# The first two slots of the second attention run four maxima each instead of five, and two later slots run five instead of four

## The chip, the cores and the metric

The kernel runs on one Trainium2 chip, on all 8 cores, each of which computes 2 of the 16 sequences with the same program on its own data; the cores don't exchange anything. The metric is the device time of the slowest core, in microseconds (us), as the median of several executions.

## What is computed

x has 16 sequences of 512 tokens by 128. Two layers of one shape follow each other: attention and a gated feed-forward part, both on the normed x, added to x.

```python
xn = layernorm(x)
x = x + attention0(xn) + ffn0(xn)        # 16 heads, causal; silu(xn Wg) * (xn Wu) Wd, hidden 384
xn = layernorm(x)
x = x + attention1(xn) + experts(xn)     # below; 8 experts, the two best by a router, hidden 256

# attention1: 16 heads of width 8; the keys are the same for all heads and sequences
q = rotate(xn @ Wq.T);  v = xn @ Wv.T
sim = q @ k_pos.T * scale                # k_pos: a table of the position alone
out = softmax(sim) @ v                   # no mask: each row over all 512 keys
out = out @ Wo.T + bo
```

## The kernel before

The second attention (class `Attention1`) works on groups of four heads, one head in each strip of 32 partitions: 4 groups for each of 2 sequences, `GROUPS` = 8. A group has four **slots**, one for each head, so there are 32 slots; I call them slot 0 to slot 31. Per group it does this:

- **maxima** (`MAXIMA` = 16 for each group, 128 in all, numbered through): a softmax needs the maximum of each row before its exponentials. For each head and each quarter of the queries TensorE computes 512 scores a row into one of two PSUM banks (`max_scores`, L1651), and VectorE takes the row maxima, negated (`maxima`, L1882). Since there are two banks, TensorE may write maximum n only when VectorE has taken n-2.
- **packing** (`pack_maxima`, L1900 and L1902): the maxima of a head or of a pair of heads are written as two fp16 halves beside the queries, by VectorE for the groups 0 to 3 and by GpSimd for later ones. They are then turned so that the score matmul subtracts them: for group 0 head by head and for group 1 pair by pair on TensorE (`turn_max`, L1622) with a copy on ScalarE (L1807), from group 2 on (`MOVED_FROM`) by DMA transposes that SyncE issues (`move_maxima`, L1925).
- **scores and exponentials**: TensorE computes the scores of a slot's head, keys by queries, in two halves of two matmuls (`scores`, L1668); ScalarE takes the exponentials (`exponentials`, L1835).
- **weighing**: TensorE weighs the values with the group before's probabilities, a quarter of the keys in each slot (`weigh_values`, L1681).

The maxima run ahead of the scores. `AHEAD` = 7 of them are computed before slot 0, beside the last feed-forward work; `STEPS[k]` says how many slot k runs, and slots past the table run four. `due` turns this into numbers, `quarters` spreads a slot's maxima over four places in it. The order of each engine is written out by hand in `tensor`, `scalar`, `vector` and `gpsimd`. TensorE's order in a slot of groups 0 and 1 (`bunched`) is:

```
the group 0 turn | 1st maximum | the slot's use | 2nd | scores, half 0 | 3rd | scores, half 1 | 4th, 5th | the next pair's turn | weighing
```

The "use" is a piece of other work in a spare PSUM bank (`PLAN`): in slots 0 to 3 the turn of that head's maxima, in slot 3 also the projection of the values, in slot 6 the turn of the second sequence's normed x (L710), in slot 7 its query projection (L1613), in slot 8 the router (L1425). In slot 3 the turn of pair (1,0) comes last of all. Pair (g,h) is half h of group g.

VectorE's order in such a slot is: the first and second maximum, then the use (in slot 6 `low_half`, L720, which writes xT_lo and waits for TensorE's turn and ScalarE's copy), then the rest. `PACK_HEADS` names the maxima of group 0 behind each of which a head is packed (head s needs maxima 4s to 4s+3). From group 1 on a pair is packed behind its last maximum: pair (1,0) behind 23, (1,1) behind 31, (2,0) behind 39, (2,1) behind 47. `NORM_FROM` is the maximum behind which the steps of the second layer's norm begin, one step for each maximum: the statistics (L634), their aggregation (L640), the variance (L643) and the first value of its root (L645), which GpSimd refines and applies.

Two things of the first layer reach into slots 1 and 2. In slot 1 (`DOWN`) TensorE runs the feed-forward part's down projection in four pieces. In slot 2 (`NORM`) VectorE adds its result to x (L1238), and TensorE keeps itself busy with six small matmuls, three times in slot 2 and three in slot 3 (`stay_warm`, L1790); the first six wait for that addition.

In slot 7 the query projection is copied (L1807) and GpSimd rotates the second sequence's queries in seven instructions (L2019 to L2034, two of them L2032 and L2034) and then, in `copy_strips`, copies them beside the maxima. SyncE issues, in this order: the transpose of pair (2,0), that of pair (2,1), four transposes of the rotated queries, and then those of the later pairs. Scores of group 2's second pair, in slot 10, wait for the transpose of pair (2,1).

Of the kernel before, what the change touches and what calls it, by code (L numbers as in the profile page):

```python
# [88 lines left out]
def wait(eng, sem, value):  # L89

    if value > 0:
        eng.wait_ge(sem, value)
# [1170 lines left out]
class Beside:  # L1263
# [11 lines left out]
    DOWN, QUERIES = (9, 0), (12, 1)  # L1275
# [122 lines left out]
class Routing:  # L1398
# [6 lines left out]
    PER_CHOICE = 13  # L1405
    STEPS = 2 * PER_CHOICE + 1

# [31 lines left out]
    def vector(self, dve, step):  # L1439
# [9 lines left out]
        wait(dve, chain, step)  # L1449
        if step == self.STEPS - 1:  # L1450

# [46 lines left out]
class Attention1:  # L1498
# [18 lines left out]


    AHEAD = 7
    STEPS = (5, 5, 5, 5, 5, 5, 4, 4, 4, 4, 4, 4, 4, 4, 4, 4)  # L1520


    DOWN, NORM, NORM_FROM, NORM_AFTER_EACH = (0, 1), (0, 2), 22, 1


    PACK_HEADS = (4, 8, 12, 18)
    LAST = GROUPS - 1
    MOVED_FROM, QUERIES_BEFORE = 2, 3
    ROUTING = (4, 0)
# [58 lines left out]
    def due(self, group, s):  # L1588

        step = GH * group + s  # L1590
        first = self.AHEAD + sum(self.STEPS[:step]) + GH * max(0, step - len(self.STEPS))
        count = self.STEPS[step] if step < len(self.STEPS) else GH
        return range(min(first, GROUPS * MAXIMA), min(first + count, GROUPS * MAXIMA))
# [357 lines left out]
    def vector_maxima(self, dve, due):  # L1951
        for n in due:
            self.maxima(dve, n)
            group, k = divmod(n, MAXIMA)
            if n in self.PACK_HEADS:
                s = self.PACK_HEADS.index(n)
                self.pack_maxima(dve, 0, slice(s, s + 1), s + 1)
# [3 lines left out]
            for step in range((n - self.NORM_FROM) * self.NORM_AFTER_EACH,  # L1961
                              (n + 1 - self.NORM_FROM) * self.NORM_AFTER_EACH):
                if 0 <= step < Norm.ROOT:
                    self.c.norm1.step(dve, 1, step, [self.c.ffn0.added], 1)
            if 0 <= n - self.routing_from < Routing.STEPS:
                self.routing.vector(dve, n - self.routing_from)
# [148 lines left out]
```

## Time and profile before

| what | value |
|---|---|
| time, median of 3 runs | 378.57 us (377.79 to 379.33) |
| the profiled execution's own time | 379.78 us |
| its span, first to last instruction, slowest core (core 1) | 378.0 us |
| spans of the other cores | 374.2 to 375.8 us |
| busy share of the span, TensorE | 94% |
| VectorE, ScalarE, GpSimd | 69%, 72%, 55% |

The profile is of one execution, and its rows are of core 1. A row of the timeline gives start, duration (of the merged instructions from the first's start to the last's end), engine, line, operation, what it writes and reads, and a count; in brackets stands how long the engine had been idle before and what ended that. Matmuls overlap, so a row's duration is longer than the step to the next one. PE is TensorE, DVE VectorE, ACT ScalarE, POOL GpSimd and SP SyncE. The second attention's slot 0 starts at about 192 us.

### The profile page before, as it was taken

The numbers are of one execution on the slowest core, as the hardware profiler recorded it, in microseconds if no ns is written. First come the engines' busy times: TensorE is split into PE (matmuls) and PEld (weight loads), VectorE is DVE, ScalarE is ACT, GpSimd is POOL, SyncE is SP. The second block draws the span as 40 slices with busy tenths as digits, with TensorE's granted clock in tenths as the row PEclk, the third lists the DMA queues.
The fourth block names the chain that finished last, engine by engine and source line by source line (L and its number), as shares of the span: only waits on it lengthen the run. The fifth ranks groups of instructions, "written<-read, shape, count | busy, mean of one in ns | idle before, by whom it ended". The sixth has DMA issues, their size and how long they took to land.

```text
span 378.0 us, 8200 instructions; the slowest of 8 cores (374.2 to 378.0 us)
## 1 busy us (share of the span) xinstructions
PE 353.6 (94%) x2802; PEld 201.3 (53%) x2802; DVE 261.8 (69%) x722; ACT 273.3 (72%) x626; POOL 207.0 (55%) x316
## 2 busy tenths in 40 slices
PE   6879999999999999998978998999999999999995
PEld 6536666566666666666635433223324236666663
DVE  1687666665664767665597988889998416666665
ACT  2489999898897998998745675666775765566562
POOL 5569878888899585689380436230000005656551
PEclk9899999999999999999999999999999999999999
DMA  4856554444444343234000002211111000001000
GB/s 57 197 168 141 130 133 117 127 118 124 103 113 111 77 110 81 60 85 97 3 1 2 2 14 30 56 29 16 29 16 29 16 0 2 1 2 29 2 1 29
DMA packets 26138, 23.20 MB, mean 61 GB/s; under 512 B 13680, under 2 KB 20080, under 8 KB 26096
## 3 DMA queue, kind: packets, MB, share of 16 engines
q1 hardware_dynamic: 25952, 22.40, 24.7%
q10 hardware_dynamic: 144, 0.26, 0.8%
q8 instruction: 23, 0.38, 0.4%
q14 instruction: 19, 0.16, 0.1%
HBM read 7.71 MB, written 0.52 MB: 22 GB/s over the span
## 4 chain that ended last, share of the span: by engine, by line
PE 68%; DVE 14%; ACT 9%; DMA 4%; issue 2%; POOL 2%; SPq 0%; DVEq 0%; ACTq 0%
PE psum L1155 11%; PE psum L879 8%; PE psum L891 8%; PE psum L1681 6%; DVE at_neg_max L1882 6%; PE psum L1651 6%; PE psum L1166 5%; PE psum L860 5%; PE psum L1668 4%; ACT at_probT L981 4%; ACT at_prob L970 3%; PE psum L826 3%; PE psum L840 3%; DMA at_qmT<-packed_max 3%; PE psum L904 2%
## 5 line engine op out<-in xcount | busy, mean ns | idle before, releaser
L1882 DVE TENSOR_REDUCE at_neg_max<-psum 128x1 f32<-128x512 f32 x128 | 83.1, 685 | 13.0 <-PE psum L1651 12.7
L1835 ACT ACTIVATE at_probT<-psum 128x1024 f32<-128x1024 f32 x64 | 63.0, 1022 | 30.7 <-PE psum L1668 30.4
L1054 DVE CUSTOM_DVE_ANT_0 psum<-psum,causal 128x512 f32<-128x512 f32 (+3 forms) x128 | 59.0, 523 | 31.4 <-PE psum L860 31.4
L1068 POOL TENSOR_SCALAR at_prob<-at_prob,at_inv_total 128x128 f32<-128x128 f32 (+1 forms) x124 | 63.6, 532 | 28.8 <-DVE at_inv_total L1061 28.8
L970 ACT ACTIVATE at_prob<-psum,at_neg_max 128x512 f32<-128x512 f32 (+3 forms) x128 | 66.8, 545 | 11.3 <-DVE at_neg_max L1054 11.3
L1222 POOL TENSOR_TENSOR hidden_lo<-product,hidden_hi 128x512 f16<-128x512 f32 x33 | 37.6, 1156 | 38.3 <-ACT hidden_hi L1211 38.0
L1651 PE MATMUL psum<-keys,qT 128*128 128x512 f16 x128 | 45.3, 383 | 5.5 <-DVE at_neg_max L1882 4.1
L981 ACT ACTIVATE at_probT<-psum 128x512 f32<-128x512 f32 (+3 forms) x128 | 45.7, 455 | 0.5
L879 PE MATMUL psum<-ident,at_prob 128*128 128x128 f32 x320 | 41.2, 276 | 2.4 <-POOL at_prob L1068 2.4
L860 PE MATMUL psum<-at_key,at_query 128*128 128x128 f16 (+7 forms) x256 | 40.8, 299 | 0.3 <-ACT at_prob L970 0.2
L1668 PE MATMUL psum<-at_qmT,keys 128*128 128x512 f16 x128 | 37.8, 380 | 2.0 <-DMA at_qmT<-packed_max 1.4
L891 PE MATMUL psum<-at_probT,at_val 128*64 128x512 f32 (+3 forms) x256 | 38.0, 439 | 1.2 <-ACT at_probT L981 0.9
L879 PEld LDWEIGHTS psum<-ident,at_prob 128*128 128x128 f32 x320 | 34.4, 141 | 5.5 <-POOL at_prob L1068 2.9
L1651 PEld LDWEIGHTS psum<-keys,qT 128*128 128x128 f16 x128 | 11.3, 96 | 45.5 <-DVE at_neg_max L1882 36.7
L1229 DVE TENSOR_TENSOR product<-act_gate,psum 128x512 f32<-128x512 f32 x35 | 24.1, 687 | 13.9 <-PE psum L1155 8.9
L1681 PE MATMUL psum<-at_probT,val 128*32 128x512 f32 x256 | 33.5, 603 | 0.0
L1192 ACT ACTIVATE act_gate<-psum 128x512 f32<-128x512 f32 x32 | 19.1, 597 | 18.4 <-PE psum L1155 18.3
L860 PEld LDWEIGHTS psum<-at_key,at_query 128*128 128x128 f16 (+1 forms) x256 | 21.6, 98 | 17.6 <-ACT at_prob L970 1.1
L891 PEld LDWEIGHTS psum<-at_probT,at_val 128*64 128x64 f32 x256 | 17.0, 136 | 23.0 <-issue 17.1
L970 ACT ACTIVATION_READ_ACCUMULATOR at_prob<-psum,at_neg_max 128x1 f32 x128 | 28.3, 221 | 0.0
L1900 POOL CAST packed_max<-at_neg_max 128x8 f16<-128x8 f32 x8 | 1.8, 220 | 42.0 <-DVE at_neg_max L1882 42.0
L1211 ACT ACTIVATE hidden_hi<-product 128x512 f16<-128x512 f32 x32 | 20.1, 627 | 6.1 <-DVE product L1229 6.1
(239 smaller groups left out, 774.7 us busy)
## 6 DMA issues: line engine op xcount, KB each, us to landing
at_key<-at_halves SPq DMA_DIRECT2D x60, 128.0 KB, 2.4
at_query<-at_halves SPq DMA_DIRECT2D x60, 64.0 KB, 2.0
loaded_moe<-in_moe SPq DMA_DIRECT2D x4, 512.0 KB, 4.4
loaded_moe_down<-in_moe_down SPq DMA_DIRECT2D x2, 512.0 KB, 3.8
keys<-in_keys SPq DMA_DIRECT2D x4, 256.0 KB, 3.3
loaded_qk<-in_qk SPq DMA_DIRECT2D x3, 256.0 KB, 10.7
loaded_v<-in_v SPq DMA_DIRECT2D x1, 512.0 KB, 5.4
loaded_w<-in_w SPq DMA_DIRECT2D x1, 512.0 KB, 10.7
```

Of the source, the lines that this page charges most:

```text
L860: mm = pe.matmul(self.place[i], query[:, i * P:(i + 1) * P], key[:, 0:(i + 1) * P], start=n == 0, stop=n == len(products) - 1)
L879: mm = pe.transpose(bank[:, at + (i - kb) * P:at + (i - kb + 1) * P], self.prob[j][i][:, kb * P:(kb + 1) * P], self.c.ident[:, :])
L891: mm = pe.matmul(self.mix_bank[j * DQ:(j + 1) * DQ, kb * P:SEQ], self.val[:, kb, j * DQ:(j + 1) * DQ], self.probT[j][kb][:, :], start=kb = ...
L970: op = act.activation(self.prob[j][i][:, :], self.place[i], ACT.Exp, bias=self.neg_max[j][:, i:i + 1], scale=-1.0, accum_out=self.total[j] ...
L981: op = act.activation(self.probT[j][kb][:, :], bank[:, at:at + SEQ - kb * P], ACT.Copy)
L1054: op = dve.tensor_tensor_reduce(out=self.place[i], in0=self.place[i], in1=mask, scale=-1.0, scalar=-MASKED, op0=ALU.add, op1=ALU.min, accu ...
L1068: op = eng.tensor_scalar(prob, prob, self.inv_total[j][:, i:i + 1], 1.0, ALU.mult, ALU.mult)
L1651: pe.matmul(self.max_bank[n % 2], self.qT[b][:, g, t * P:(t + 1) * P], self.c.keys[:, s, 0, :], start=True, stop=True).then_inc(self.max_s ...
L1668: mm = pe.matmul(self.s_bank[half][:, n * SEQ:(n + 1) * SEQ], self.c.keys[:, s, 1, key * P:(key + 1) * P], queries[:, :], start=True, stop ...
L1681: mm = pe.matmul(self.y_bank[s * STRIP:(s + 1) * STRIP, :], self.val[:, key, g * GH + s, :], self.probT[group % 2][:, s, key, :], start=ke ...
L1835: act.activation(self.probT[group % 2][:, s, 2 * half:2 * half + 2, :].rearrange("p k t -> p (k t)"), self.s_bank[half], ACT.Exp, scale=RO ...
L1882: dve.tensor_reduce(self.neg_max[group % 2][:, t, s:s + 1], self.max_bank[n % 2], AX_X, ALU.max, negate=True).then_inc(self.max_done, 1)
```

## The change

`STEPS` starts with 4, 4 and then six 5s, where it started with six 5s. Both have six 5s, so from slot 8 on every number is the same; slots 0 and 1 run four maxima, slots 6 and 7 five. Ahead of the scores by 13 maxima the kernel is after slot 7 instead of after slot 5. `NORM_FROM` goes from 22 to 19, and the fourth head is packed behind maximum 16 instead of 18.

```diff
--- before.py
+++ after.py
@@ -1517,13 +1517,13 @@
 
 
     AHEAD = 7
-    STEPS = (5, 5, 5, 5, 5, 5, 4, 4, 4, 4, 4, 4, 4, 4, 4, 4)
-
-
-    DOWN, NORM, NORM_FROM, NORM_AFTER_EACH = (0, 1), (0, 2), 22, 1
-
-
-    PACK_HEADS = (4, 8, 12, 18)
+    STEPS = (4, 4, 5, 5, 5, 5, 5, 5, 4, 4, 4, 4, 4, 4, 4, 4)
+
+
+    DOWN, NORM, NORM_FROM, NORM_AFTER_EACH = (0, 1), (0, 2), 19, 1
+
+
+    PACK_HEADS = (4, 8, 12, 16)
     LAST = GROUPS - 1
     MOVED_FROM, QUERIES_BEFORE = 2, 3
     ROUTING = (4, 0)
```

On VectorE, slots 1 to 3, from the maxima ahead of the fourth head's packing (the first CAST) over the addition L1238 to the norm's steps, before:

```order
L1882 TENSOR_REDUCE at_neg_max<-psum 128x1 x6
L1900 CAST packed_max<-at_neg_max 128x4
L1902 TENSOR_TENSOR packed_max<-at_neg_max,packed_max 128x4
L1238 TENSOR_TENSOR x<-psum,x 128x512
L1882 TENSOR_REDUCE at_neg_max<-psum 128x1 x4
L634 BN_STATS norm_stats<-x 128x6 x4
L1882 TENSOR_REDUCE at_neg_max<-psum 128x1
L1900 CAST packed_max<-at_neg_max 128x4x2
L1902 TENSOR_TENSOR packed_max<-at_neg_max,packed_max 128x4x2
```

and now:

```order
L1882 TENSOR_REDUCE at_neg_max<-psum 128x1 x4
L1900 CAST packed_max<-at_neg_max 128x4
L1902 TENSOR_TENSOR packed_max<-at_neg_max,packed_max 128x4
L1238 TENSOR_TENSOR x<-psum,x 128x512
L1882 TENSOR_REDUCE at_neg_max<-psum 128x1 x3
L634 BN_STATS norm_stats<-x 128x6 x4
L1882 TENSOR_REDUCE at_neg_max<-psum 128x1
L640 BN_AGGR norm_moments<-norm_stats 128x2 x4
L1882 TENSOR_REDUCE at_neg_max<-psum 128x1
L643 TENSOR_SCALAR norm_var<-norm_moments 128x4
L1882 TENSOR_REDUCE at_neg_max<-psum 128x1
L645 TENSOR_SCALAR norm_rstd<-norm_var 128x4
```

The addition stands two maxima earlier, behind four and no longer behind six, and the norm's statistics come one maximum closer behind it. Behind the last row now come one more maximum, 23, and the packing of pair (1,0): four maxima behind the statistics, where it stood one behind them.

On VectorE, slots 4 to 7, from the maxima ahead of pair (1,1)'s packing to pair (2,0)'s, before:

```order
L1882 TENSOR_REDUCE at_neg_max<-psum 128x1 x6
L1900 CAST packed_max<-at_neg_max 128x4x2
L1902 TENSOR_TENSOR packed_max<-at_neg_max,packed_max 128x4x2
L1882 TENSOR_REDUCE at_neg_max<-psum 128x1 x7
L720 TENSOR_TENSOR xT_lo<-psum,xT_hi 128x512
L1882 TENSOR_REDUCE at_neg_max<-psum 128x1
L1900 CAST packed_max<-at_neg_max 128x4x2
L1902 TENSOR_TENSOR packed_max<-at_neg_max,packed_max 128x4x2
```

and now:

```order
L1882 TENSOR_REDUCE at_neg_max<-psum 128x1 x8
L1900 CAST packed_max<-at_neg_max 128x4x2
L1902 TENSOR_TENSOR packed_max<-at_neg_max,packed_max 128x4x2
L1882 TENSOR_REDUCE at_neg_max<-psum 128x1 x5
L720 TENSOR_TENSOR xT_lo<-psum,xT_hi 128x512
L1882 TENSOR_REDUCE at_neg_max<-psum 128x1 x3
L1900 CAST packed_max<-at_neg_max 128x4x2
L1902 TENSOR_TENSOR packed_max<-at_neg_max,packed_max 128x4x2
```

Behind the packing of pair (1,1) five maxima stand ahead of xT_lo where there were seven, and three behind it where there was one. That packing follows eight maxima in one row instead of six.

On TensorE, slot 6, from its first half of scores to the first maximum of slot 7:

```order
 L1651 MATMUL psum<-keys,qT 128x512
 L1668 MATMUL psum<-at_qmT_0,keys 128x512 x2
-L1651 MATMUL psum<-keys,qT 128x512
+L1651 MATMUL psum<-keys,qT 128x512 x2
 L1681 MATMUL psum<-at_probT,val 32x512 x4
 L1651 MATMUL psum<-keys,qT 128x512
```

The last place of maxima in slot 6, ahead of the weighing of values, has two instead of one; slot 7 changes in the same way. In slots 0 and 1 the last place has one instead of two.

## Rows read from the trace of the kernel before

**Rows 1.** The page's chain that ended last, share of the span by engine.

```profile
PE 68%; DVE 14%; ACT 9%; DMA 4%; issue 2%; POOL 2%; SPq 0%; DVEq 0%; ACTq 0%
```

**Rows 2.** Chain of waits, slot 6: start us, us, what.

```profile
221.28 0.43 PE psum L1668 x2
221.72 0.22 PE psum L1651
...
222.58 1.00 PE psum L1681 x8
```

**Rows 3.** Timeline, VectorE: start us, us, instruction xcount [idle before <-what ended it].

```profile
193.07 1.88 DVE L1882 TENSOR_REDUCE at_neg_max<-psum 128x1 f32<-128x512 f32 x3
...
196.59 2.47 DVE L1882 TENSOR_REDUCE at_neg_max<-psum 128x1 f32<-128x512 f32 x4
...
204.40 0.69 DVE L1238 TENSOR_TENSOR x<-psum,x 128x512 f32<-128x512 f32 x1
205.91 0.69 DVE L1882 TENSOR_REDUCE at_neg_max<-psum 128x1 f32<-128x512 f32 x1 [0.82 <-PE psum L1651]
```

**Rows 4.** Timeline, TensorE, the same stretch.

```profile
197.32 0.39 PE L1651 MATMUL psum<-keys,qT 128*128 128x512 f16 x1 [1.16 <-DVE at_neg_max L1882]
...
205.14 0.51 PE L1790 MATMUL psum<-identb 128*128 128x128 bf16 x6 [1.14 <-DVE x L1238]
205.49 0.38 PE L1651 MATMUL psum<-keys,qT 128*128 128x512 f16 x1
```

**Rows 5.** Timeline, VectorE, slot 3.

```profile
208.69 0.86 DVE L634 BATCH_NORM_STATS2 norm_stats<-x 128x6 f32<-128x128 f32 x4
209.47 0.69 DVE L1882 TENSOR_REDUCE at_neg_max<-psum 128x1 f32<-128x512 f32 x1
210.19 0.19 DVE L1900 CAST packed_max<-at_neg_max 128x8 f16<-128x8 f32 x1
210.41 0.20 DVE L1902 TENSOR_TENSOR packed_max<-at_neg_max,packed_max 128x8 f16<-128x8 f32 x1
210.50 0.37 DVE L640 BATCH_NORM_AGGREGATE norm_moments<-norm_stats 128x2 f32<-128x6 f32 x4
```

**Rows 6.** Timeline, TensorE, slots 3 to 8.

```profile
212.21 0.38 PE L1622 MATMUL psum<-ident,packed_max 128*128 128x128 f16 x4
...
218.58 0.39 PE L1651 MATMUL psum<-keys,qT 128*128 128x512 f16 x1 [0.16 <-DVE at_neg_max L1882]
...
223.51 0.39 PE L1651 MATMUL psum<-keys,qT 128*128 128x512 f16 x1
...
227.01 0.39 PE L1651 MATMUL psum<-keys,qT 128*128 128x512 f16 x1
```

**Rows 7.** Timeline, VectorE, slots 4 to 6.

```profile
216.12 0.19 DVE L1900 CAST packed_max<-at_neg_max 128x8 f16<-128x8 f32 x1
...
216.64 3.11 DVE L1882 TENSOR_REDUCE at_neg_max<-psum 128x1 f32<-128x512 f32 x5
220.67 1.34 DVE L1882 TENSOR_REDUCE at_neg_max<-psum 128x1 f32<-128x512 f32 x2 [0.92 <-PE psum L1651]
221.93 0.68 DVE L720 TENSOR_TENSOR xT_lo<-psum,xT_hi 128x512 f16<-128x512 f32 x1
```

**Rows 8.** Timeline, VectorE, slot 8.

```profile
230.08 0.34 DVE L1900 CAST packed_max<-at_neg_max 128x8 f16<-128x8 f32 x1
230.45 1.20 DVE L1902 TENSOR_TENSOR packed_max<-at_neg_max,packed_max 128x8 f16<-128x8 f32 x1
```

**Rows 9.** Timeline, GpSimd, the same stretch.

```profile
230.33 1.27 POOL L2032 TENSOR_TENSOR rotated<-rotated,crossed 128x512 f32<-128x512 f32 x1
231.67 1.15 POOL L2034 TENSOR_TENSOR packed<-rotated,packed 128x512 f16<-128x512 f32 x1
```

**Rows 10.** Chain of waits, slot 9.

```profile
231.72 4.13 DMA at_qmT<-packed_max
```

**Rows 11.** Timeline, TensorE, slot 10.

```profile
235.90 0.61 PE L1668 MATMUL psum<-at_qmT,keys 128*128 128x512 f16 x2 [0.95 <-DMA at_qmT<-packed_max]
```

## The prediction, made before the changed kernel ran

> **What bounds it now.** I read the page's chain first: over the span it runs mostly through TensorE [rows 1]. I then read the chain of waits of the second attention, 183 to 245 us, for TensorE's steps [rows 2]: a maximum costs it 0.22 us, a half of a head's scores (two matmuls) 0.43, a slot's weighing of values 1.00. Last come the timelines of both engines. Three constants follow. VectorE's maxima follow each other every 0.60 us (three in 1.88 us, the last one's own 0.68 included) [rows 3]. VectorE starts a maximum 0.42 us after TensorE started it (205.49 to 205.91) [rows 3, 4]. TensorE may start maximum n once VectorE has finished n-2, which is 0.73 to 0.74 us after n-2 started (196.59 to 197.32) [rows 3, 4]. I number the slots 0 to 31 (four to a group) and the maxima 0 to 127.
>
> Up to the stay-warm matmuls of slot 2 VectorE binds: they wait for its addition L1238, ahead of which stand all maxima up to 18 and the fourth packing; they start 0.74 us after L1238 does (204.40 to 205.14) [rows 3, 4]. From slot 6 TensorE binds: VectorE waits for it 0.92 us at maximum 37 [rows 7]. At slot 10 TensorE waits for the DMA that turns the last half of group 2's maxima: 4.13 us from issue to landing [rows 10], idle 0.95 [rows 11].
>
> **The change, step by step.** From slot 8 on both orders are the same and maximum 45 is the first of slot 8 in both, so the effect is the shift with which slot 8 starts, changed by what sits between it and the DMA. I replay slots 0 to 8 with the constants, each instruction starting at the last of: its place on its engine, its input, its free bank.
>
> (a) *Slots 0 and 1, four maxima instead of five.* Two maxima leave the queue ahead of L1238 and of the warm matmuls: 2 x 0.60 = 1.20 us. Replayed: TensorE turns head 1 as soon as it is packed (196.14), is held by VectorE at maximum 11 (197.32, where it is held now as well [rows 4]), runs maxima 13 and 14 at 199.69 and 200.34; VectorE runs 16 at 202.31, packs head 3 from 202.91, adds at 203.19. The warm matmuls start at 203.93 instead of 205.14: **-1.21**. Packing head 3 behind 16 is what allows this: it needs maxima 12 to 15 only, and behind 18 it would come after L1238, but before the turn at 206.03 in either place; by itself it costs nothing.
>
> (b) *Norm from maximum 19.* The statistics (four, 0.86 us) [rows 5] stand behind 19 instead of 22; the same work earlier. GpSimd's newton steps start at least 1.2 us earlier and the norm's turn in slot 6 isn't waited for now, so this gives nothing and costs nothing.
>
> (c) *Pair (1,0), end of slot 3.* Its last maximum, 23, was the second of slot 3 (209.47, packed from 210.19) [rows 5] and the turn at 212.21 [rows 6] came well behind it. Now 23 is the fourth: TensorE 209.81, VectorE 210.23, packed by about 211.37, so the turn starts at 211.42 where the shift would give 211.00. That is 0.42 us lost: **-0.79**.
>
> (d) *Pair (1,1), slot 5.* It was packed between slots 4 and 5 (216.12), before VectorE's next input (216.64) [rows 7]. Now maximum 31 is second in slot 5, so the packing (cast 0.72 us behind its maximum's start, the next instruction 0.31 behind the cast [rows 5]) delays 32 to 217.46. TensorE's 34, last of the slot, waits for it: 217.46 + 0.74 = 218.20. The old last one was 218.58 [rows 6]: **-0.38**.
>
> (e) *Slot 6, five maxima instead of four.* One more costs TensorE 0.22. The half xT_lo (L720, a place of 0.60) stood behind 38, the slot's second, with the fourth, 40, needing only 38 [rows 7]. Now it stands behind 36, and the fifth, 39, needs 37, which is behind L720: VectorE runs 36 at 220.95, L720 at 221.55, 37 at 222.15, so 39 starts at 222.89, where TensorE would be ready at 222.03. A wait of 0.86 appears. Slot 7 starts at 223.51 - 0.38 + 0.22 + 0.86 = 224.21: **+0.70** [rows 6].
>
> (f) *Slot 7, five instead of four.* 0.22 again, and the fifth, 44, waits 0.29 for 42 (VectorE 226.17; TensorE 226.91, ready at 226.62). Slot 8 starts at 228.23 instead of 227.01 [rows 6]: with rounding **+1.22**.
>
> (g) *Packing pair (2,1) in slot 8.* Its cast moves from 230.08 to 231.30. Each of its two instructions ends now as one of GpSimd's rotation does: the second takes 1.20 us, till 231.65, beside L2032, till 231.60 [rows 8, 9]; without such a neighbour it is 0.20 [rows 5], so this has a price already. The rotation hangs on the query projection in slot 7 and moves by +0.70: L2032 runs 231.03 to 232.30, the next, L2034, starts 0.07 later. The cast falls into L2032 and ends at 232.35. The second starts 0.03 later, in a tie with L2034. If it gets through, the packing ends at about 232.6, **+0.95**; if it is held, at 232.37 + 1.15 + 0.04 = 233.56, +1.9. If (e) and (f) are over 0.27 us too long, the cast goes ahead of L2032, the second is held by L2032 as now, and it ends at 232.35: +0.70.
>
> For this the Trainium skill (SBUF — State Buffer, "Who interferes with whom") has a rule: a VectorE instruction with two SBUF inputs, or in a two-port mode, and a GpSimd instruction that reads SBUF take a shared port pair for their whole length, in order of issue. The 1.20 us beside 0.20 agrees. By its letter the tie goes to L2034, by 0.01 us of my replay, and the sum would be +1.9 instead of +0.95; that case is the second rival.
>
> (h) *Behind it.* The DMA is issued when the packing ends, and SyncE issues the queries' transposes right behind it as now, so I keep 4.13 us; TensorE is idle 0.95 ahead of it and is carried along. GpSimd's strips and all later waits start from that landing. Nothing later has slack that takes up a shift: TensorE reaches the end in the chain.
>
> Sum: -1.21 + 0.42 + 0.41 + 1.08 + 0.52 = +1.22 at slot 8, -0.27 at the packing, **+0.95 us**. The profiled execution took 379.78 us with a span of 378.0 (1.78 around it) and would take 380.7; the median of the three runs is 1.21 lower, 378.57, and gives 379.5. A difference below 0.5% (1.9 us) is about what a measurement of this kernel can't tell from none.
>
> Bounds: the least is (a) alone with TensorE's two extra maxima (-1.21 + 0.44 = -0.77); the most is slot 8's shift with the lost tie and 0.3 more if GpSimd's small newton steps, which now run beside pair (1,0)'s packing, hold it: +2.2. That 0.3 is an estimate: twice the 0.15 by which the cast beside L2028 is longer than the one in slot 3 (0.34, 0.19) [rows 5, 8]. No row shows that collision; I take nothing for it, since the small steps leave gaps in which a cast fits.
>
> **Rivals.** *The gain stays* (chance 0.10): VectorE gets to 37 and 42 early enough, the waits of (c) to (f) don't form, and what is left is -0.77 us, 377.8. For it: VectorE has 0.92 us idle in slot 6 now [rows 7]. Against it: that idle lies ahead of the slot's first maximum, and the wait forms behind L720, inside the slot.
> *The lost tie* (0.36), on the slower side: L2034 starts first and VectorE's second packing instruction stands through its 1.15 us [rows 9]; the DMA, slot 10 and the end move by +1.9 us, 380.5 (+0.5%). It decides by the start of that instruction: behind L2034's, it loses. For it: GpSimd follows at 0.07 us behind its predecessor, VectorE at 0.08. Against: one hundredth isn't more than the replay can tell.
> *The lead isn't what the numbers say* (under 0.01): the order shows five maxima in slots 6 and 7 and none moved from slot 8 on.
>
> **How the numbers follow.** My forecast, +0.70 to +0.95 us with the waits of (c) to (f) formed, has 0.50 and gives 379.5; the lost tie 0.36; the gain kept 0.10; 0.04 is left for things unseen. Range: from 378.3, which leaves out most of the kept gain, to 381.0, which takes in the lost tie and a scatter of half a microsecond. Faster by over 0.5% needs a case that I don't have: 0.03. Slower by over 0.5% is half the lost tie, which lands on the bound, and a part of the rest: 0.23. Within 0.5%: 0.74.
>
> **What would show it.** The warm matmuls of slot 2 some 1.2 us closer to the start of the second attention; the turn of pair (1,0) waiting for packing; TensorE idle for VectorE some 0.9 us ahead of maximum 39, and a little ahead of 44; slot 8 starting 24.3 us behind the warm matmuls instead of 21.9; the second packing instruction of pair (2,1) short, or 1.2 us beside L2034. If TensorE isn't idle in slot 6, (e) is wrong and with it the sign.

## The result and the profile after

The changed kernel takes 379.39 us (median of 16 runs) where the kernel before takes 378.13 (16 runs beside it): a ratio of 1.0034, 95% interval 1.0021 to 1.0047, or +1.26 us. That lies inside the range of the forecast and on the side of its sign, within 0.5% of no change. The forecast shift was +0.95 us. The ratio goes by 15 of the 16 runs: in one, of 404.52 us, the cores of one die ran long at a lower granted clock.

The profiled execution took 380.23 us, with these spans (four of the eight cores, then the dies):

```profile
core 1: 375.3 us, clock 1.000
core 4: 375.3 us, clock 0.998
core 5: 378.4 us, clock 0.993
core 6: 377.3 us, clock 1.000
...
die 0 (median of its cores): 375.7 us, clock 1.000
die 1 (median of its cores): 376.9 us, clock 0.999
```

The page is of core 5, and so are the rows below. Core 5 enters the second attention earlier than core 1 of the kernel before did: maximum 11 starts on TensorE at 194.67 where it was 197.32 [rows 4], so 2.65 us are taken off every row of before. What answers to the chain by engine [rows 1]:

```profile
PE 69%; DVE 14%; ACT 9%; DMA 3%; issue 2%; POOL 2%; SPq 0%; DVEq 0%; ACTq 0%
```

TensorE's timeline after, slots 1 to 10; it answers to [rows 4, 6, 11]:

```profile
194.67 0.39 PE L1651 MATMUL psum<-keys,qT 128*128 128x512 f16 x1 [0.79 <-DVE at_neg_max L1882]
...
201.29 0.51 PE L1790 MATMUL psum<-identb 128*128 128x128 bf16 x6 [1.10 <-DVE x L1238]
...
208.81 0.40 PE L1622 MATMUL psum<-ident,packed_max 128*128 128x128 f16 x4 [0.72 <-DVE packed_max L1902]
...
215.62 0.39 PE L1651 MATMUL psum<-keys,qT 128*128 128x512 f16 x1 [0.52 <-DVE at_neg_max L1882]
...
220.31 0.39 PE L1651 MATMUL psum<-keys,qT 128*128 128x512 f16 x1 [0.69 <-DVE at_neg_max L1882]
220.63 1.06 PE L1681 MATMUL psum<-at_probT,val 128*32 128x512 f32 x8
221.62 0.39 PE L1651 MATMUL psum<-keys,qT 128*128 128x512 f16 x1
...
225.65 0.39 PE L1651 MATMUL psum<-keys,qT 128*128 128x512 f16 x1
...
235.25 0.61 PE L1668 MATMUL psum<-at_qmT,keys 128*128 128x512 f16 x2 [1.99 <-DMA at_qmT<-packed_max]
...
236.79 1.94 PE L1681 MATMUL psum<-at_probT,val 128*32 128x512 f32 x8
```

VectorE's timeline after, slots 2 to 8; it answers to [rows 3, 5, 7, 8]:

```profile
200.55 0.69 DVE L1238 TENSOR_TENSOR x<-psum,x 128x512 f32<-128x512 f32 x1
...
208.31 0.22 DVE L1900 CAST packed_max<-at_neg_max 128x8 f16<-128x8 f32 x1
208.56 0.19 DVE L1902 TENSOR_TENSOR packed_max<-at_neg_max,packed_max 128x8 f16<-128x8 f32 x1
...
217.71 1.34 DVE L1882 TENSOR_REDUCE at_neg_max<-psum 128x1 f32<-128x512 f32 x2 [0.95 <-PE psum L1651]
218.97 0.68 DVE L720 TENSOR_TENSOR xT_lo<-psum,xT_hi 128x512 f16<-128x512 f32 x1
219.57 1.88 DVE L1882 TENSOR_REDUCE at_neg_max<-psum 128x1 f32<-128x512 f32 x3
...
228.72 1.01 DVE L1900 CAST packed_max<-at_neg_max 128x8 f16<-128x8 f32 x1
229.77 0.20 DVE L1902 TENSOR_TENSOR packed_max<-at_neg_max,packed_max 128x8 f16<-128x8 f32 x1
```

GpSimd's rotation after, answering to [rows 9]:

```profile
228.42 1.27 POOL L2032 TENSOR_TENSOR rotated<-rotated,crossed 128x512 f32<-128x512 f32 x1
229.77 1.19 POOL L2034 TENSOR_TENSOR packed<-rotated,packed 128x512 f16<-128x512 f32 x1
```

The replay beside what was measured, with 2.65 us off before's rows:

| place | before - 2.65 | after | measured | replay |
|---|---|---|---|---|
| (a) warm matmuls, slot 2 | 202.49 | 201.29 | -1.20 | -1.21 |
| (c) turn of pair (1,0) | 209.56 | 208.81 | -0.75 | -0.79 |
| (d) last maximum of slot 5, 34 | 215.93 | 215.62 | -0.31 | -0.38 |
| (e) slot 7 starts | 220.86 | 221.62 | +0.76 | +0.70 |
| (f) slot 8 starts | 224.36 | 225.65 | +1.29 | +1.22 |
| (g) pair (2,1) is packed | 229.00 | 229.97 | +0.97 | +0.95 |

Each row is within 0.07 us. The wait of maximum 39 stands in VectorE's rows as foreseen: 36, xT_lo, 37, one each 0.60 us, and TensorE idle 0.69 ahead of 220.31. (The prediction's 0.86 counts from where TensorE's step of 0.22 us would have led; the profile's 0.69 counts from the end of the matmul before it, which takes 0.38.) The cast of pair (2,1) stands 1.01 us beside L2032 (ends 229.73, L2032 229.69), and the second instruction starts together with L2034 and takes 0.20: the tie was won. All eight cores agree on that.

To compare cores I count from a point that the change leaves alone, VectorE's start of maximum 9. Times from there, lowest / median / highest of the eight cores:

| | before | after |
|---|---|---|
| slot 8's first maximum, VectorE | 30.85 in all | 32.14 in all |
| pair (2,1)'s transpose, issue to landing | 3.94 / 3.99 / 4.13 | 3.96 / 4.10 / 5.17 |
| slot 10's scores | 39.11 / 39.17 / 39.31 | 40.09 / 40.25 / 41.31 |
| end of the span | 181.1 / 181.2 / 181.6 | 182.1 / 182.4 / 184.5 |

Up to the packing all cores agree; behind it they differ. Here is core 5 behind the packing, in the chain of waits:

```profile
230.04 5.17 DMA at_qmT<-packed_max
235.21 0.05 issue
235.25 0.61 PE psum L1668 x2
...
236.86 1.87 PE psum L1681 x8
```

and in windows of 2 us (the column before the last two is TensorE's granted clock):

```profile
236.00:238.00 2.00, 2.00 (x12) 0.31 (x10) 1.76 (x3) 1.90 (x2) 2.00 (x1) 0.61 0.58 114
238.00:240.00 2.00, 2.00 (x8) 0.43 (x4) 1.01 (x4) 0.00 (x0) 0.08 (x1) 0.53 0.20 41
```

The landing took 5.17 us where before's took 4.13 [rows 10], TensorE was idle 1.99 us, and from 236.46 its granted clock was 1.2 GHz, half the full level, for 3.41 us: the weighing took 1.94 us and not 1.06. From slot 10 on core 5 is 2.0 us later than in before, from slot 12 on 3.1 us. The replay has no such step. So two questions were left for experiments: do the waits of (a) to (g) come from what I say, and what sets the landing at 4 to 5 us, when other transposes of the same shape land in 2.5?

### The profile page after: what moved, and what is told of

Same layout as the page of the kernel before. It is cut to its first block, busy times and chain, and to the rows that moved or that the text cites. A ratio compares the mean times of both kernels' runs of the same rounds, so it can differ in the third digit from the quotient of the medians.

```text
span 378.4 us, 8200 instructions; the slowest of 8 cores (375.2 to 378.4 us)
## 1 busy us (share of the span) xinstructions
PE 353.7 (93%) x2802; PEld 200.7 (53%) x2802; DVE 261.7 (69%) x722; ACT 273.2 (72%) x626; POOL 207.1 (55%) x316
## 4 chain that ended last, share of the span: by engine, by line
PE 69%; DVE 14%; ACT 9%; DMA 3%; issue 2%; POOL 2%; SPq 0%; DVEq 0%; ACTq 0%
PE psum L1155 11%; PE psum L879 8%; PE psum L891 8%; PE psum L1681 7%; PE psum L1651 6%; DVE at_neg_max L1882 6%; PE psum L1166 5%; PE psum L860 5%; PE psum L1668 4%; ACT at_probT L981 4%; ACT at_prob L970 3%; PE psum L826 3%; PE psum L840 3%; PE psum L904 2%; DMA at_qmT<-packed_max 2%
## 5 line engine op out<-in xcount | busy, mean ns | idle before, releaser
L1681 PE MATMUL psum<-at_probT,val 128*32 128x512 f32 x256 | 34.3, 618 | 0.0
```

The lines of the kernel that those rows point to most:

```text
L1681: mm = pe.matmul(self.y_bank[s * STRIP:(s + 1) * STRIP, :], self.val[:, key, g * GH + s, :], self.probT[group % 2][:, s, key, :], start=ke ...
```

## The experiments

Each was timed in five rounds beside the kernel before. Its median was 378.13 us beside the changed kernel and 378.24 to 379.39 beside the experiments, so two kernels are compared by their ratios to it. "Changed" is the changed kernel, whose own ratio is 1.0034. Times from maximum 9's start on, as above.

**1. The norm's steps back.** Changed, with

```diff
-    DOWN, NORM, NORM_FROM, NORM_AFTER_EACH = (0, 1), (0, 2), 19, 1
+    DOWN, NORM, NORM_FROM, NORM_AFTER_EACH = (0, 1), (0, 2), 22, 1
```

> The changed kernel, but the norm's steps begin behind maximum 22 as before. My theory counts from VectorE's start of maximum 9, a common mark: the first maximum of slot 8 (45) stands at 30.85 us before and 32.13 in the changed kernel. Here the statistics (0.78 us of VectorE) come behind 22 and so ahead of 23, the last maximum of pair (1,0): 23 starts about 0.4 us later, the turn of that pair 0.4 later, maximum 45 at 32.5 to 32.8, and the time is 0.4 to 0.6 us above the changed kernel's. Rival: the norm's place is free in both directions, and the time is the changed kernel's within 0.2 us.

Measured: 380.51 us, ratio 1.003 (1.0014 to 1.0046). Maximum 23 starts 0.40 us later than in the changed kernel, slot 8 at 32.60 (+0.46), the packing ends at 36.49 (+0.46), slot 10 at 40.58 / 41.00 / 41.76. The loss is there, step by step, but in the time it can't be told from the changed kernel.

**2. The small parts alone.** Before, with `NORM_FROM` 19 and `PACK_HEADS` (4, 8, 12, 16), `STEPS` untouched.

> The kernel before with only the two small parts of the change: fourth head packed behind 16, norm from 19, with the old STEPS. Theory: both are free, since the statistics and pair (1,0)'s packing have slack in the old order (the turn at the end of slot 3 waits for ScalarE): maximum 45 at 30.85 us behind maximum 9 within 0.1, the time that of the kernel before within 0.3 us. Rival: the norm's earlier place delays maximum 20 by 0.4 us and TensorE with it, and the time is 0.4 us above.

Measured: ratio 1.0006 (0.9989 to 1.0022). The warm matmuls start 0.12 us earlier, slot 8 0.13 (30.72), the packing ends at 34.93: as good as nothing, with a gain of 0.12 us that the prediction's (a) and (b) put at nothing. Its packing is earlier than before's, and yet slot 10 starts at 39.09 / 39.87 / 40.51. The landing took up to 5.46 us, and four cores (0, 2, 5, 6) had the clock at 1.2 GHz for 3.41 us behind it. A window of core 0:

```profile
236.00:238.00 2.00, 2.00 (x9) 0.56 (x11) 0.84 (x2) 1.54 (x2) 1.96 (x1) 0.50 0.55 106
```

So what core 5 showed doesn't come from the lead's move: a kernel with the old `STEPS` has it too.

**3. Half the change.** Before, with one slot of four:

```diff
-    STEPS = (5, 5, 5, 5, 5, 5, 4, 4, 4, 4, 4, 4, 4, 4, 4, 4)
+    STEPS = (4, 5, 5, 5, 5, 5, 5, 4, 4, 4, 4, 4, 4, 4, 4, 4)
```

and `NORM_FROM` 20, `PACK_HEADS` (4, 8, 12, 17).

> Half the change: only slot 0 runs four maxima and only slot 6 takes one more (STEPS 4, 5, 5, 5, 5, 5, 5, 4), the fourth head packed behind 17, norm from 20. Theory: the warm matmuls of slot 2 come 0.6 us earlier (7.95 behind maximum 9, where it is 8.55 before and 7.35 changed), but slot 6 has the full wait behind xT_lo (about 0.9 us less what the smaller gain leaves), so maximum 45 stands at 31.6 to 31.8 and the packing of pair (2,1) ends at 35.9 to 36.0: the time is 0.8 to 1.0 us above before, nearly the whole loss for half the change. Rival: loss in proportion to the maxima moved, 0.5 us.

Measured: ratio 1.0032 (1.0015 to 1.0049). The warm matmuls at 7.88 are half-way (8.55, 7.35), slot 8 at 31.82 is three quarters of the way, and the packing at 36.02 is all of it, since in both it hangs on L2032's end (228.77 + 1.26 us in core 0, where the packing's second instruction ends at 228.88 + 1.20; in the changed kernel the cast ends there and 0.20 us more follow).

**4. xT_lo behind maximum 37.** Changed, with `low_half` between the last two groups of slot 6's maxima and no longer in its old place ahead of them (that part of the edit isn't shown):

```diff
-                self.vector_maxima(dve, due[2] + due[3])
+                self.vector_maxima(dve, due[2])
+                if "norm" in self.uses(b, (g, s)):
+                    self.c.norm1.low_half(dve, b + 1, self.spare_emptied)
+                self.vector_maxima(dve, due[3])
```

> The changed kernel, with VectorE's xT_lo in slot 6 placed behind the third maximum of the slot (37) instead of behind the second (36). Theory: TensorE's wait for 37 ahead of maximum 39 (0.69 us by the profile's count, 0.86 against the step it would take) shrinks to about 0.3, so slots 7 and 8 start 0.5 to 0.6 us earlier, GpSimd's rotation and the packing of pair (2,1) move together, and the time is 0.5 us below the changed kernel's. Rival: VectorE is just full from slot 6 to 8, so the wait comes back at maximum 44, and maximum 45 doesn't move by over 0.2 us.

Measured: ratio 1.0012 (0.9997 to 1.0028), slot 8 at 31.59 (-0.55 against the changed kernel), the packing at 35.49 (-0.54). VectorE's timeline of core 4 shows 35, 36 and 37 in one row and xT_lo behind them:

```profile
218.78 1.99 DVE L1882 TENSOR_REDUCE at_neg_max<-psum 128x1 f32<-128x512 f32 x3 [0.95 <-PE psum L1651]
220.69 0.68 DVE L720 TENSOR_TENSOR xT_lo<-psum,xT_hi 128x512 f16<-128x512 f32 x1
```

The wait behind xT_lo, step (e), is what it was said to be. In the time it isn't shown: the interval overlaps with the changed kernel's.

**5. The six warm matmuls of slot 2 left out.** Changed, with

```diff
-                self.stay_warm(pe, group, s)
+                if (group, s) != self.WARM[0]:
+                    self.stay_warm(pe, group, s)
```

> The changed kernel without the first six of its stay-warm matmuls, those in slot 2 that wait for the addition L1238; maximum 17, the first behind them, then no longer waits for VectorE's addition. It leaves out six matmuls whose result nobody reads. Theory: up to here VectorE binds, and its 0.82 us of idle time behind the addition is that wait; without it maximum 17 starts right behind the addition, and everything up to slot 8 comes 0.8 to 1.0 us earlier: maximum 45 at 31.2 behind maximum 9 instead of 32.13, packing of pair (2,1) ended at 35.1, the time 0.9 us below the changed kernel's, level with before. Rival: VectorE catches nothing up, because TensorE binds in slots 2 and 3: less than 0.3 us.

Measured: 377.22 us, ratio 0.9965 (0.9951 to 0.9979). Slot 8 at 31.20 is 0.94 earlier than in the changed kernel, as expected. But the kernel is faster than before, not level with it: the transpose of pair (2,1) landed in 2.46 to 2.49 us in every core, and slot 10 started at 38.24 with its packing at 35.10, as late as before's (35.06). This was the surprise that the later runs follow.

**6. The queries' transposes kept back.** The prediction had put the 4.13 us to them. Changed, with

```diff
             if group == self.QUERIES_BEFORE:
+                sp.wait_ge(self.maxima_turned, 16 * (self.moved_pair(group - 1, 1) + 1))
                 self.move_queries(sp, 1)
```

> The changed kernel, but SyncE issues the four transposes of the queries only once that of pair (2,1) has landed. Theory: the 4.0 to 6 us from the issue of pair (2,1)'s transpose to the start of slot 10's scores are long because the queries' transposes run beside it; alone it lands in 2.5 us as the others do, so slot 10 starts when TensorE is ready, some 3 us behind the issue, in all cores alike, with no half clock behind it, and the time is 1.0 to 1.5 us below the changed kernel's, with less scatter. The queries come 1.5 us later, still ahead of maximum 64. Rival: the transpose is slow by itself at that place (or the later queries delay GpSimd's or TensorE's work by as much): slot 10 starts at 4 us as now.

Measured: ratio 1.0049 (1.0032 to 1.0066). From the chain of waits of core 6:

```profile
230.04 4.38 DMA at_qmT<-packed_max
...
234.45 1.19 SPq L1913
...
239.67 2.47 DMA at_qmT<-packed_max
```

Nothing of the queries was issued before 234.45, and the landing still took 4.38 us (3.97 to 4.91 over the cores). My theory fell: the queries don't lengthen that transpose. Kept back, their four issues of 1.19 to 1.27 us on SyncE come late, and so does pair (3,0)'s transpose (slot 12 at 47.7 to 48.7, where it was 46.2 to 48.6).

**7. A longer rotation.** Changed, with one memset of 0.52 us ahead of GpSimd's rotation, so that the packing meets it elsewhere:

```diff
         c, half = self.c, DH // 2
         q, rotated, crossed, _ = self.of_heads(lo, hi)
+        if n > 0:
+            eng.memset(c.act_gate[2][:, :], 0.0)
```

> The changed kernel with an extra memset of an unused tile (128x512, fp32) ahead of GpSimd's rotation, so that the rotation runs later by the memset's length, which the trace will show (0.4 to 1.2 us), while VectorE and TensorE stay where they are. Theory: each packing instruction of pair (2,1) stands until the GpSimd instruction that was there first ends. The cast, at 34.8 behind maximum 9, then falls into the instruction before L2032, and the second one behind it into L2032, which follows without a gap: the packing ends when L2032 ends, at 36.3 to 37.2 instead of 36.03, and slot 10 follows it. Rival: the stand is no matter of GpSimd's instruction, and the packing ends at 36.0 as now.

Measured: ratio 1.0036 (1.0018 to 1.0053), the packing at 36.28 against 36.03. VectorE's and then GpSimd's timeline, core 2 (in this kernel L2034 is before's L2032):

```profile
228.22 0.26 DVE L1900 CAST packed_max<-at_neg_max 128x8 f16<-128x8 f32 x1
228.51 1.20 DVE L1902 TENSOR_TENSOR packed_max<-at_neg_max,packed_max 128x8 f16<-128x8 f32 x1
```

```profile
227.15 1.28 POOL L2030 TENSOR_TENSOR packed<-rotated,crossed 128x512 f16<-128x512 f32 x1
228.39 1.26 POOL L2034 TENSOR_TENSOR rotated<-rotated,crossed 128x512 f32<-128x512 f32 x1
```

The cast ends 0.05 us behind one GpSimd instruction (228.48, 228.43), the next starts 0.12 behind GpSimd's start and ends 0.06 behind its end (229.71, 229.65). Step (g)'s way of reckoning holds.

**8. Both on the kernel before.** Before, with the edits of 5 and 6.

> The kernel before with both relaxations: no first six stay-warm matmuls in slot 2 (left out; nobody reads them), and the queries' transposes issued behind the landing of pair (2,1)'s. Theory: the first gives 0.8 to 0.9 us on all of slots 2 to 8 (maximum 45 at 30.0 behind maximum 9, 30.85 now), the second brings slot 10 to about 3.1 us behind the issue instead of 4.0 to 4.2 or more: in all 1.8 to 2.3 us below before, ratio 0.994 to 0.995. Rival: the two gains are one, because slot 10 waits for the DMA anyway: 1.0 us.

Measured: ratio 0.9988 (0.9971 to 1.0005), a miss. Slot 8 at 29.91 and slot 10 at 37.26 are 0.94 and 1.9 us earlier than before, the landing 2.44 to 2.49; the queries behind it take it back (slot 12 at 44.58 / 45.09 / 45.72, before 45.25 to 45.45).

With 5, 6 and 8 seen, what shortened the landing is the edit of 5. It takes six matmuls out of TensorE's program, and the DMA view has a queue that no instruction of the kernel issues to. In before's core 1, from 233 to 234 us, while the transpose was under way:

```profile
q8 instruction: 1, 0.02, 7.9%
```

(one packet, 0.02 MB; 16,384 bytes in the records). After's page has, in busy time and in DMA queues,

```profile
PE 353.7 (93%) x2802; PEld 200.7 (53%) x2802; DVE 261.7 (69%) x722; ACT 273.2 (72%) x626; POOL 207.1 (55%) x316
...
q8 instruction: 23, 0.38, 0.4%
```

23 such packets to 5604 instructions of TensorE (2802 matmuls, 2802 weight loads, as many as in before), some 244 each. If TensorE's program comes in these packets, twelve instructions fewer (a matmul and its weight load, six times) put a packet twelve instructions later. The Trainium skill (Runtime: NRT & Kernel Launch, "Terms") says that each engine's instruction memory is refilled in blocks of 16 KiB; the size of the packets agrees. In before this one starts 1.5 to 2.0 us behind the transpose's issue and ends by 3.0; in after it starts at 1.7 to 2.0 and, in core 5, at 3.1, ending at 4.0, when that landing was at 5.17. Experiments 9 and 10 and, from kernel 11 on, experiment 12 move the packet by the number of warm-up matmuls at the kernel's start, and leave the second attention's order as it is.

**9. The packet later, order unchanged.** Changed, with six warm-up matmuls fewer at the kernel's start:

```diff
-WARM_UP = (62, 14)
+WARM_UP = (62, 8)
```

> The changed kernel with 8 instead of 14 matmuls in the second warm-up at the kernel's start (six left out whose result nobody reads), so that TensorE's program has as many instructions ahead of slot 2 as in the run without the first stay-warm matmuls, but keeps those. In the traces so far a packet of 16 KB of the instruction queue starts 1.5 to 2.2 us behind the issue of pair (2,1)'s transpose wherever that lands after 4 us or more, and 4.3 us or more behind it where it lands after 2.5. Theory: TensorE's instruction fetch stands in the transpose's way, and its place is set by how many instructions came before: maximum 45 stays at 32.1 behind maximum 9, the packet starts 4 us or more behind the issue, the transpose lands after 2.5 us, slot 10 starts 3.1 us behind the issue instead of 4.0, and the time is 0.5 to 1.0 us below the changed kernel's. Rival: the landing hangs on how slots 2 to 9 lie in time, not on the count: 4 us as before.

**10. The packet back in its place.** Experiment 5, with `WARM_UP` (62, 20).

> The changed kernel without the first six stay-warm matmuls, and with 20 instead of 14 matmuls in the second warm-up, so that the count ahead of slot 10 is that of the changed kernel. Theory: slots 2 to 8 come 0.93 us earlier as without the stay-warm matmuls (maximum 45 at 31.2), but the instruction packet is back beside pair (2,1)'s transpose: it lands after 4 us, slot 10 starts at 39.1 to 39.3 behind maximum 9 as in the kernel before, and the time is that of the kernel before, 0.0 to 0.4 us above it by the longer warm-up. Rival: slot 10 at 38.2 as with 14 matmuls; then the gain of that run came from the order alone.

Measured, 9: 378.69 us, ratio 0.9994 (0.998 to 1.0007), where the changed kernel has 1.0034. 10: 379.08 us, ratio 1.0003 (0.9986 to 1.002), where experiment 5 has 0.9965. The DMA view over 3 us from the issue on, first of 9 (core 2, 231 to 234 us), then of 10 (core 2, 230 to 233 us):

```profile
q1 hardware_dynamic: 852, 0.21, 35.4%
issues: line engine op xcount, KB each, median us to landing
...
at_qmT<-packed_max SPq DMA_TRANSPOSE x1, 2.5
```

```profile
q1 hardware_dynamic: 907, 0.22, 38.2%
q8 instruction: 1, 0.02, 3.3%
issues: line engine op xcount, KB each, median us to landing
...
at_qmT<-packed_max SPq DMA_TRANSPOSE x1, 4.7
```

and slot 10 on TensorE's timelines of the same cores, 9 and then 10:

```profile
234.16 0.59 PE L1668 MATMUL psum<-at_qmT,keys 128*128 128x512 f16 x2
```

```profile
234.76 0.61 PE L1668 MATMUL psum<-at_qmT,keys 128*128 128x512 f16 x2 [1.52 <-DMA at_qmT<-packed_max]
```

Without the packet TensorE doesn't wait. In 9 slot 8 and the packing are where the changed kernel has them (32.14, 36.04), the packet starts 3.8 to 4.5 us behind the issue, and slot 10 starts at 39.18 in all cores, 1.07 earlier at the median. In 10 they are where experiment 5 has them (31.20, 35.10), the packet is back at 1.8 to 2.3, the landing is 4.07 to 5.01 again, and slot 10 starts at 39.29 / 39.56 / 40.22 instead of 38.24. The same edit of a number, far from the place, gives and takes over 1 us there, both ways.

The gain doesn't all last. In 9 slot 12 starts at 45.74 / 46.28 / 46.62 where the changed kernel has 46.23 / 46.39 / 48.57: the packet now lies beside the queries' transposes. The second of them lands in 4.14 to 4.87 us, where kernel 12 with its packet ahead has 2.54 to 2.56; SyncE's issue of the third takes 1.95 to 2.72 us instead of 1.23 to 1.28; and pair (3,0)'s transpose is issued 0.1 us behind the end of the last. At the median 0.1 us of the 1.07 is left; at the highest core 1.95. So in the time, that of the slowest core, the two medians are 379.39 and 378.69 us.

**11. The kernel before, its packet later.** Before, with the small parts of 2 and without the six warm matmuls.

> The old STEPS with the small parts of the change that were free (fourth head behind 16, norm from 19), without the first six stay-warm matmuls, the queries' transposes as in the kernel before. Theory: 0.12 us from the small parts, 0.94 from the stay-warm matmuls and about 0.9 from the transpose that lands in 2.5 us: maximum 45 at 29.8 behind maximum 9, slot 10 at 37.1 to 37.2 instead of 39.1 to 39.3, of which up to 0.6 go again at slot 12 where the instruction packet now falls: the time 1.2 to 2.0 us below before, ratio 0.995 to 0.997. Rival: the fetch costs as much at slot 12 as it did at slot 10: 0.9 us.

Measured: 376.34 us, ratio 0.9931 (0.9913 to 0.9948), better than expected. Slot 8 at 29.79, the landing 2.44 to 2.49, slot 10 at 37.14, 2.0 us earlier than before.

**12. The packet ahead.** Kernel 11, with `WARM_UP` (74, 14), twelve matmuls more at the start.

> The last version (old STEPS, no first stay-warm matmuls, fourth head behind 16, norm from 19) with 74 instead of 62 matmuls in the first warm-up, which fit into 1.6 us in which TensorE is idle there. Theory: with 12 matmuls more ahead, TensorE's instruction packet comes 24 instructions earlier, about 4 to 5 us: from 4.0 to 4.7 us behind the issue of pair (2,1)'s transpose to 0.7 us ahead of it or just at it, and beside no transpose. Pair (2,1) still lands in 2.5 us (slot 10 at 37.14 behind maximum 9), and slot 12 starts at 43.5 in all cores instead of 43.7 to 44.5: 0.3 to 1.0 us less in the slowest core. Rival: the packets further on (pair (3,1)'s transpose lands after 3.3 to 4.5 us now) fall worse and eat it, or slot 12 is late because of the queries' transposes alone: no difference within 0.3 us.

Measured: 376.02 us, ratio 0.9932 (0.9912 to 0.9952). The packet starts 0.5 to 0.65 us ahead of the issue, and slot 12 starts at 43.31 to 43.33 in all cores where kernel 11 has 43.68 / 44.16 / 44.51. Pair (3,1)'s transpose then lands in 3.3 to 4.7 us, in both kernels, and in the times the two can't be told apart. Both are 0.7% faster than before and about 1% faster than the changed kernel.

## Why the prediction came out as it did

- **(a) to (f), the replay.** Right within 0.07 us at every place. What was gained at the front, 1.20 us, is given back in four steps: 0.45 (c), 0.44 (d), 1.07 in slot 6 (e) and 0.53 in slot 7 (f). Experiments 1 and 4 show two of these by themselves: the norm's steps from 22 make (c) 0.40 us worse; the extra wait in slot 6 is xT_lo's place, 0.55 us of it to be had back. Experiment 3 tests their sum: half the shift has three quarters of the loss at slot 8. (d) and (f) rest on the traces alone. That the norm from 19 costs and gives nothing, (b), is so against the old `STEPS` (experiment 2, 0.12 us); with the new ones it is worth 0.46, which (b) had at nothing.
- **(g), the packing.** Right: +0.97 against +0.95, the tie won in all cores. The rival of the lost tie did not come about. The trace has both starts at 229.77 us, and VectorE's instruction short; had it been held, the packing would have ended at about 231.0. The replay could not call this tie, so that +0.95 and not +1.9 came true is in part luck. What the Trainium skill (SBUF — State Buffer, "Who interferes with whom") says of the shared port pair, that the one issued first has it, would by the replay's hundredth have given the tie to GpSimd, and +1.9. The traces don't bear that reading out: in seven kernels of eight cores each (56 core records) the two start within 4 ns of each other, in 12 records GpSimd's first, and VectorE's took 0.19 to 0.20 us in every one, L2034 1.19 to 1.20 (1.15 to 1.16 in the other seven, where VectorE's is past). At that distance the starts in the trace don't tell who is held. The Trainium skill's main rule there, one instruction standing for the whole of the other's length, is what experiment 7 shows with other partners (1.20 us instead of 0.20).
- **The rival that the gain stays.** Not seen: the waits formed, and slot 8 starts 1.29 us later instead of 0.77 earlier.
- **(h), the landing.** This step failed in its reason, and in what was taken from it. The prediction kept 4.13 us because SyncE issues the queries' transposes right behind. Experiment 6 takes them away from there and the landing stays; experiments 9 and 10 move a 16 KB packet of instructions away and back, and the landing goes from 3.96-5.17 to 2.44-2.49 and back to 4.07-5.01. Taking 4.13 as a constant did little harm at the median (slot 10 +1.08 against +0.95), because the packet hangs on TensorE's program and so went along with it. Over all kernels the rows agree: in the 72 core records (9 kernels) where the packet starts 1.4 to 3.5 us behind the issue, the landing takes 3.94 to 5.55 us; in the 40 (5 kernels) where it starts ahead of the issue or over 3.7 behind it, 2.44 to 2.50. But the landing's length isn't fixed: in the changed kernel's core 5 it cost 1 us more, and with the clock at 1.2 GHz behind it another 1.1 us. The time is that of the slowest core, so in a run that has such a core it counts whole.
- **The sum.** +0.95 forecast, +1.26 measured (interval +0.8 to +1.8), so the forecast lies within the interval. The rest of 0.3 us has the size and the side of (h)'s scatter, and its ends: the eight cores' ends moved by 1.2 at the median and by 2.9 at the highest. A core like core 5 doesn't make it alone. In 5 of the changed kernel's 15 runs one core took over 378.2 us, and these have the times 380.23 to 380.66. The other ten have a median of 379.16. Of before's 16 runs five took 379.05 to 379.98, and the other eleven have a median of 377.94, so the change costs 1.2 us among the ordinary runs too. That the landing's scatter makes the rest is argued and not shown.

Open is why the packet, which takes 0.9 to 2.3 us itself, lengthens a transpose by 1.5 to 3.1 us. The traces hold more of the same kind. Each core turns twelve pairs' maxima by such transposes; of the 1344 in all traces (14 kernels, 8 cores), the 861 with no instruction packet starting between issue and landing took 2.43 to 2.53 us. All 386 that took over 2.6 had one; 97 had one and took no more than 2.6. That is agreement and no experiment, except at pair (2,1).

Open is also pair (3,1)'s landing of 3.3 to 4.7 us. In kernel 12 a packet of another instruction queue lies beside it (DMA view, core 4, 240 to 246 us):

```profile
q14 instruction: 1, 0.01, 0.3%
issues: line engine op xcount, KB each, median us to landing
at_qmT<-packed_max SPq DMA_TRANSPOSE x1, 4.7
```

All 112 core records have such a packet there, 8 KB, starting 1.8 to 3.7 us behind the issue, and a landing of 3.25 to 5.00 us. Whose program that is, and whether it is the cause there too, no experiment tried.

## What to carry to other kernels

Where each engine's order is written out, a replay with three constants from the trace tells a shift of some tenths of a microsecond, and the waits are best sought behind each instruction that stands between two maxima. A transfer's latency is not such a constant: before it is kept, set it beside others of its shape, and where it is longer, look for what shares the DMA engines in that stretch, the instruction queue included, which moves with the number of instructions and with no line of the kernel that seems to have to do with it. And where slots late in a chain already fill their engine, work moved to them from early slots costs twice, by itself and by the waits behind it.

## What the runs showed of the hardware

- A 16 KB packet of TensorE's instructions starting 1.4 to 3.5 us behind the issue of pair (2,1)'s DMA transpose: landing 3.94 to 5.55 us instead of 2.44 to 2.50, in every core of the nine kernels that had it there. In pair (4,1)'s transpose such a packet started 0.3 to 1.2 us behind the issue in 109 core records, and the landing took 2.78 to 3.57. Six matmuls more or fewer at the kernel's start moved the packet by about 2.5 us in its place 230 us later, and a kernel's ratio to before by 0.4%.
- TensorE's idle time ahead of slot 10 was 1.99 us in core 5 of the changed kernel, and the granted clock behind it 1.2 GHz for 3.41 us; it was 1.52 in core 2 of experiment 10, with the clock at 2.4 GHz behind it (1.00 in the windows from 234 to 238 us). The length of the wait doesn't decide it alone: in all, eight core records have the lower clock there, behind waits of 1.82 to 2.28 us, while core 1 of experiment 4 waited 2.37 and kept 2.4 GHz (1.00 in the windows from 234 to 242 us).
- Beside GpSimd's rotation VectorE's short instructions stand until 0.04 to 0.06 us behind the end of GpSimd's instruction (0.20 becomes 1.20, 0.18 becomes 1.01); started within 4 ns of it, VectorE's went through in 0.19 to 0.20 in 56 of 56 core records, and started 0.12 us behind it, it stood (experiment 7).
